# Two groups of four narrow attention heads in one output buffer, and one values matmul for narrow and wide heads

### What is the reference?

```
# L0, stage a
attn = softmax(einsum('bhcn,bhcm->bhnm', q, k) * SCALE)      # 8 heads, 16 channels each
out  = einsum('bhnm,bhcm->bhcn', attn, v).reshape(b, c, h, w)
x    = x + einsum('oc,bchw->bohw', proj_w, out) + proj_b
...
# L2, stage c
standard_out = 8 heads of 16 channels, values enc @ wv.T
parts        = 2 heads of 64 channels, values enc @ wv0.T and enc @ wv1.T
combined     = concatenate([standard_out, multi_out], -1)    # 256 channels
fused        = silu(combined @ ff_w1.T + ff_b1) @ ff_w2.T + ff_b2
```

### Which lines change?

The second S group's heads get their 16 output rows in the rows that the first group leaves free. Its values stand in columns 16 to 31 of a head's 32, with the ones in column 0, so its output goes through a buffer of its own, `late`, from which four DMAs (`move`) copy rows 16 to 31 of each head into the first group's `osb`, after the first group's row of sums has been read from there. Both groups then have one `norm` and one projection matmul with full weights. The projection goes in two pieces of 512 columns instead of four of 256. In stage c `v` makes narrow and wide values in one matmul of 256 columns, in two steps (slots begin + 4 and begin + 6); `vd` is gone as a step, and three copies on DVE spread the result. Stage a's `v` keeps its matmul and has two copies for one.

```diff
-            piece(ahead + (begin + 4 if mixed else 2) + i, "v", b, i)
+            piece(ahead + (begin + 4 + i * 2 if mixed else 2 + i), "v", b, i)
         if mixed:
-            for i in range(2):
-                piece(ahead + begin + 6 + i, "vd", b, i)
...
+            if g == 1:
+                add(done + 0.05, "move", b)
             add(done + 3.2, "wide", b, g)
-            add(done + 4.7, "norm", b, g)
+            if g:
+                add(done + 4.7, "norm", b, g)
         done = start + size + (13 if mixed else 9)
-        for i in range(4):
-            piece(done + i, "proj", b, i)
+        for i in range(2):
+            piece(done + 2 * i, "proj", b, i)
...
+        home = lambda p, g: late if g == 1 else osb[p][g // 2]
+        sum_row = lambda g: 0 if g == 1 else HD
...
+                if kind == "move":
+                    sp.wait_ge(sums_in, 16 * (number(b, 0) + 1))
+                    sp.wait_ge(evacuated, evac_n["evac", b, 1, 1])
+                    for h in range(4):
+                        rows = slice(32 * h + HD, 32 * h + 32)
+                        sp.dma_start(osb[p][0][rows, :], late[rows, :]).then_inc(moved, 16)
...
-                    if j:
-                        sp.wait_ge(norm_done, j)
+                    normed = n_out * b + (g == 2)
+                    if normed:
+                        sp.wait_ge(norm_done, normed)
                     if groups[g].kind == "S":
                         for h in range(n):
                             src = scratch["inverse"][j % 2][h:h + 1, :].to_broadcast([rows, N])
-                            sp.dma_start(wide[width * h:width * h + rows, :], src).then_inc(wide_ready, 16)
+                            at = width * h + HD * g
+                            sp.dma_start(wide[at:at + rows, :], src).then_inc(wide_ready, 16)
...
                 if kind == "norm":
...
+                    else:
+                        pool.wait_ge(moved, 64 * (b + 1))
-                    nc.gpsimd.tensor_tensor(osb[p][g][:, :], osb[p][g][:, :], wide[:, :], ALU.mult).then_inc(norm_done, 1)
+                    nc.gpsimd.tensor_tensor(mine[:, :], mine[:, :], wide[:, :], ALU.mult).then_inc(norm_done, 1)
...
-                        mm = nc.tensor.matmul(slot[:, 0, P * c:P * c + P], xin[:, at:at + P], W[kind], start=True, stop=True)
+                        first = v_wide * c
+                        mm = nc.tensor.matmul(slot[:, first // 512, first % 512:first % 512 + v_wide], xin[:, at:at + P], W["v"],
+                                              start=True, stop=True)
...
-                    pe.wait_ge(norm_done, n_g * (b + 1))
-                    for g in range(n_g):
-                        mm = nc.tensor.matmul(slot[:, 0, 0:256], W["proj"][g], osb[p][g][:, cut], start=(g == 0), stop=(g == n_g - 1))
+                    pe.wait_ge(norm_done, n_out * (b + 1))
+                    for i in range(n_out):
+                        mm = nc.tensor.matmul(slot[:, 0, :], W["proj"][i], half_of(osb[p][i], step[2]), start=(i == 0), stop=(i == n_out - 1))
...
                 if kind == "evac":
+                    if g == 1:
+                        if b:
+                            act.wait_ge(moved, 64 * b)
+                            act.wait_ge(sums_in, 16 * (number(b - 1, g) + 1))
...
+                    by_chunk = flat(slot)[:, 0:4 * v_wide].rearrange("p (c w) -> p c w", c=4)
+                    if mixed:
+                        nc.vector.tensor_copy(vd[p][:, blocks, :], by_chunk[:, :, P:2 * P])
+                    nc.vector.tensor_copy(vs[p][:, blocks, 0:4, 0:16], by_chunk[:, :, 0:64].rearrange("p c (h d) -> p c h d", d=HD))
+                    nc.vector.tensor_copy(vs[p][:, blocks, 4:8, 16:32],
+                                          by_chunk[:, :, 64:128].rearrange("p c (h d) -> p c h d", d=HD)).then_inc(mr_free, 1)
...
-def padded_heads(w):
+def paired_heads(w):
-    t = np.zeros((2, 4, 32, w.shape[0]), w.dtype)
-    t[:, :, :HD] = w.T.reshape(2, 4, HD, w.shape[0])
-    return t.reshape(2, P, w.shape[0])
+    return w.T.reshape(2, 4, HD, w.shape[0]).transpose(1, 0, 2, 3).reshape(P, w.shape[0])
```

More of the change, by code:

```diff
@@ L173, in attend @@
     st_n = numbered(steps, qk=1, dqk=1, score=2)
-    mr_n = numbered(steps, bound=1, v=1, vd=1, pair=1, turn=1, dsum=1, proj=1)
+    mr_n = numbered(steps, bound=1, v=1, pair=1, turn=1, dsum=1, proj=1)
     pv_n = numbered(steps, pv=1)
@@ L199, in attend @@
         e = [sb(f"e{i}", [P, 4, 512]) for i in range(4)]
-        osb = [[sb(f"osb{p}{g}", [P, N]) for g in range(n_g)] for p in range(2)]
+        n_out = n_g - 1
+        osb = [[sb(f"osb{p}{i}", [P, N]) for i in range(n_out)] for p in range(2)]
+        late = sb("late", [P, N])
         mx = [sb(f"mx{p}", [P, 2, 2, KC, 2]) for p in range(2)]
@@ L235, in attend @@
         sums_in, inverse_ready, inverse_stored = sem("sums_in"), sem("inverse_ready"), sem("inverse_stored")
-        wide_ready, norm_done, stored = sem("wide_ready"), sem("norm_done"), sem("stored")
+        wide_ready, norm_done, stored, moved = sem("wide_ready"), sem("norm_done"), sem("stored"), sem("moved")
         block = ctx.enter_context(nc.Block())
+        home = lambda p, g: late if g == 1 else osb[p][g // 2]
+        sum_row = lambda g: 0 if g == 1 else HD
         n_loads = 2 if mixed else 1
         n_s = 1 + mixed
+        v_wide = 2 * P if mixed else P
         set_of = lambda b: 0 if most is not None else b
@@ L260, in _ @@
                     if b:
-                        sp.wait_ge(mr_full, max(mr_n[kind, b - 1, 1] for kind in (("v", "vd") if mixed else ("v",))))
+                        sp.wait_ge(mr_full, mr_n["v", b - 1, 1])
                         sp.wait_ge(st_full, max(st_n[kind, b - 1, 1, 1] for kind in (("qk", "dqk") if mixed else ("qk",))))
@@ L266, in _ @@
                 if kind == "residual" and res is not None and b < NB:
-                    sp.wait_ge(mr_free, mr_n["proj", b - 1, 3])
+                    sp.wait_ge(mr_free, mr_n["proj", b - 1, 1])
                     sp.dma_start(res[:, :], res_in[b]).then_inc(res_loaded, 16)
@@ L309, in _ @@
                         sp.wait_ge(evacuated, evac_n["evac", b, g, 1])
-                        sp.dma_start(sums_t[j % 2][:, :], osb[p][g][16:P:32, :]).then_inc(sums_in, 16)
+                        sp.dma_start(sums_t[j % 2][:, :], home(p, g)[sum_row(g):P:32, :]).then_inc(sums_in, 16)
                     else:
@@ L340, in _ @@
                 if kind == "store":
-                    sp.wait_ge(mr_free, mr_n["proj", b, 3])
+                    sp.wait_ge(mr_free, mr_n["proj", b, 1])
                     sp.dma_start(out[b], y[:, :]).then_inc(stored, 16)
@@ L397, in _ @@
                     g = step[2]
-                    j = number(b, g)
+                    mine = osb[p][g // 2]
                     pool.wait_ge(wide_ready, wide_n[b, g])
@@ L484, in _ @@
                         if half == 0:
-                            pe.wait_ge(mr_free, mr_n["v" if width == 32 else "vd", b, 1])
+                            pe.wait_ge(mr_free, mr_n["v", b, 1])
                         k = evac_n["evac", b, g, half]
@@ L547, in _ @@
                     g, half = step[2:]
-                    if b > 1:
-                        act.wait_ge(mr_full, mr_n["proj", b - 2, 3])
+                    if g == 1:
+                        if b:
+                            act.wait_ge(moved, 64 * b)
+                            act.wait_ge(sums_in, 16 * (number(b - 1, g) + 1))
+                    elif b > 1:
+                        act.wait_ge(mr_full, mr_n["proj", b - 2, 1])
                     act.wait_ge(pv_done, pv_n["pv", b, g, half, KC - 1])
-                    nc.scalar.activation(half_of(osb[p][g], half), po, ACT.Copy).then_inc(evacuated, 1)
+                    nc.scalar.activation(half_of(home(p, g), half), po, ACT.Copy).then_inc(evacuated, 1)
         @block.vector
@@ L558, in _ @@
             for p in range(2):
-                nc.vector.memset(vs[p][:, :, :, 16:32], 0.0)
+                nc.vector.memset(vs[p][:, :, 0:4, 16:32], 0.0)
+                nc.vector.memset(vs[p][:, :, 4:8, 0:16], 0.0)
                 nc.vector.memset(negm[p][:, :], 0.0)
@@ L582, in _ @@
             for p in range(2):
-                nc.vector.memset(vs[p][:, :, :, 16:17], 1.0).then_inc(const_ready, 1)
+                nc.vector.memset(vs[p][:, :, 0:4, 16:17], 1.0)
+                nc.vector.memset(vs[p][:, :, 4:8, 0:1], 1.0).then_inc(const_ready, 1)
             if mixed:
@@ L623, in _ @@
                     nc.vector.tensor_copy(reach[:, :], slot[:, 0, 0:n_w]).then_inc(mr_free, 1)
-                if kind in ("v", "vd"):
+                if kind == "v":
                     blocks = slice(4 * step[2], 4 * step[2] + 4)
@@ L674, in _ @@
                 if kind == "proj":
-                    cut = slice(256 * step[2], 256 * step[2] + 256)
                     if step[2] == 0:
@@ L682, in _ @@
                     if final == "bias":
```

(20 more changed lines are left out.)

10 lines of the change are left out of this document (2 added, 8 removed).

### Where does the old version spend its time?

The page is one execution under the profiler, slowest core; times in us unless marked ns, Lnnn a source line. Parts: engine busy times, 40 slices in busy tenths (PEclk is TensorE's granted clock), DMA queues, the critical chain, the costliest instruction groups (busy, mean ns, idle before and its releaser), DMA issues. The chain is left out here.

```text
span 4975.6 us, 70697 instructions
## 1 busy us (share of the span) xinstructions
PE 4325.8 (87%) x26514; PEld 1326.0 (27%) x26514; DVE 3676.5 (74%) x4195; ACT 3120.4 (63%) x5565; POOL 1629.0 (33%) x894
## 2 busy tenths in 40 slices
PE   3989999999997767399999999999999999678888
PEld 1222222222221643122222222222222222223332
DVE  6999899989992347677777777777777777278774
ACT  1888788887885325177766666666777666434443
POOL 1111111111110013133344444444334443346666
PEclk7999999999996887599999999999999999889999
DMA  2212213212211224211111111011111110111211
GB/s 60 53 42 67 49 42 68 51 44 63 51 38 35 68 76 169 68 36 44 42 44 44 40 40 35 22 44 44 44 42 44 44 36 13 39 52 66 72 57 54
DMA packets 140187, 253.74 MB, mean 51 GB/s; under 512 B 56144, under 2 KB 56144, under 8 KB 139728
## 3 DMA queue, kind: packets, MB, share of 16 engines
q1 hardware_dynamic: 139856, 249.35, 18.5%
HBM read 155.27 MB, written 85.13 MB: 48 GB/s over the span
## 5 line engine op out<-in xcount | busy, mean ns | idle before, releaser
L640 DVE TENSOR_REDUCE c_mx<-banks 128x2 f32<-128x1024 f32 x1280 | 1536.5, 1223 | 535.8 <-PE banks L452 333.7
L545 ACT ACTIVATE c_e<-banks 128x512 f32<-128x512 f32 x2560 | 1387.8, 595 | 686.9 <-PE banks L478 325.1
L640 DVE TENSOR_REDUCE a_mx<-banks 128x2 f32<-128x1024 f32 x1024 | 1220.4, 1222 | 154.5 <-PE banks L444 141.1
L545 ACT ACTIVATE a_e<-banks 128x512 f32<-128x512 f32 x2048 | 1110.7, 595 | 270.1 <-PE banks L468 251.7
L493 PE MATMUL banks<-a_e,a_vs 128*32 128x512 f32 x4096 | 569.5, 629 | 0.0
L493 PE MATMUL banks<-c_e,c_vs 128*32 128x512 f32 x4096 | 546.4, 605 | 0.0
L395 POOL TENSOR_TENSOR c_esum<-c_e,c_esum 128x1024 f32<-128x1024 f32 x224 | 527.0, 2353 | 41.3 <-ACT c_e L545 21.8
L444 PE MATMUL banks<-a_stack 48*128 48x512 f16 x2048 | 391.1, 393 | 108.6 <-DVE a_mx L640 67.7
L444 PE MATMUL banks<-c_stack 48*128 48x512 f16 x2048 | 385.3, 393 | 89.1 <-DVE c_mx L640 65.7
L468 PE MATMUL banks<-a_stack 50*128 50x512 f16 x2048 | 409.5, 396 | 48.0 <-ACT a_e L545 42.1
L468 PE MATMUL banks<-c_stack 50*128 50x512 f16 x2048 | 398.8, 386 | 24.2 <-ACT c_e L545 18.1
(11 more groups left out here) (314 smaller groups left out, 4876.1 us busy)
## 6 DMA issues: line engine op xcount, KB each, us to landing
a_stack<-q_halves SPq DMA_DIRECT2D x96, 128.0 KB, 3.4
a_stack<-k_halves SPq DMA_DIRECT2D x96, 128.0 KB, 6.9
c_stack<-q_halves SPq DMA_DIRECT2D x96, 128.0 KB, 4.4
c_stack<-k_halves SPq DMA_DIRECT2D x96, 128.0 KB, 5.8
a_res<-in_x SPq DMA_DIRECT2D x16, 512.0 KB, 4.2
a_xin<-in_x SPq DMA_DIRECT2D x16, 512.0 KB, 4.5
q_halves<-a_parts SPq DMA_DIRECT2D x16, 512.0 KB, 3.0
k_halves<-a_parts SPq DMA_DIRECT2D x16, 512.0 KB, 2.8
```

Source lines behind the costliest of these rows:

```text
L545: nc.scalar.activation(e[q % 4][:, 2 * i + h, :], bank_of(n - 1 + h), ACT.Exp).then_inc(st_free, 1)
L640: nc.vector.tensor_reduce(mx[j % 2][:, :, i, qc, half], slot[:, :, :], AX.X, ALU.max).then_inc(mr_free, 1)
```

### How fast was the old version?

| what | value |
|---|---|
| median of 3 runs | 4960.7 us (4957.57 to 4984.99) |
| profiled execution: span from first to last instruction | 4975.6 us |
| PE busy in the span | 4325.8 us (87%) |
| DVE busy | 3676.5 us (74%) |
| ACT busy | 3120.4 us (63%) |
| POOL busy | 1629.0 us (33%) |
| time that DMA packets took, share of 16 engines | 18.5% |

### What happened to the run time?

The edit saved 1.6% of the run time.

The changed kernel takes 4884.15 us (median of 4 runs, 4876.84 to 4894.81), the kernel before, beside it, 4959.17: ratio 0.9836, 95% interval 0.981 to 0.9861. The medians lie 75 us apart; the ratio makes it 1.6% or 81 us (69 to 94). Forecast were 4896 us, a range of 4868 to 4935, and 65 us, so the gain is somewhat larger than forecast. The profiled execution is the slowest of the four.

A forecast was written before the change was run, and what follows sets the result against it. PE was taken to bound stage c and no engine stage a, with pieces lengthening PE's slots. Projections 32.4 + 28.8, values 0 and ends 4 made 65 us off 4960.7: 4896 us, range 4868 to 4935.

The forecast's parts named there:

- Projection, stage a: Stage a's projection slots: two stay at 3.47 us, two fall to 2.39; gain 2.16 us an image, 32.4 us.
- Rival 1: Projection slots: what lighter slots win is paid back on DVE, giving 4927 us; chance 0.15.
- Rival 3: Whole images: a DVE and ACT chain sets the pace, only the ends' 4 us are won, 4957 us; chance 0.06.
- Projection, stage c: Stage c's projection slots: two grow to 4.21 us, two fall to 2.39; gain 1.92 us an image, 28.8 us.
- Values: Values pieces: PE's saving in stage c is taken up by DVE's copies and waits; counted as nothing.
- Moves: SP's queue behind the second group's sums: four DMAs lie in the wait for the inverse, delaying nothing.
- Rival 4: PE's wait for the norm at the projection: late moves stall every image, 4986 us at 6 us; chance 0.06.
- Ends: Projections standing alone after each stage's last image: fewer columns, 2 us less each, 4 us.
- The sum: Whole kernel: 32.4 + 28.8 + 0 + 4 = 65 us, or 1.31%, giving 4896 us.
- rival 2: Stage c's values slots: new waits bring a lower-clock spell into each image, 37.5 us back, 4933 us; chance 0.09.

The follow-up runs named there:

- e2: Changed kernel with its projection again in four pieces of 256 columns, groups still merged: 4933.59 us, ratio 0.9947 to the kernel before.
- e4: Changed kernel plus four extra pieces an image, each a 2-column matmul and copy that nothing reads: 4975.4 us, ratio 1.0004 to the kernel before.
- e3: Kernel before with its projection in two pieces of 512 columns, nothing merged and no moves: 4955.28 us, ratio 0.9971.
- e1: Changed kernel with stage c's values apart again, two narrow and two wide pieces: 4883.34 us, ratio 0.984 to the kernel before.
- e8: e7's edit, plus stage c's values pieces put between wide pairs and the image's load moved along: 4865.88 us, ratio 0.9783 to the kernel before.
- e5: Changed kernel with the four moves placed behind the reads into `wide`: 4891.63 us, ratio 0.9843 to the kernel before.
- e6: Changed kernel with the four moves 2.5 slots later still than in e5: 4950.49 us, ratio 0.9975 to the kernel before.
- e7: Changed kernel with DVE's `reach`, which the small `bound` matmul needs, one slot earlier in stage a: 4882.76 us, ratio 0.9822 to the kernel before.

### Why was the prediction right?

**Projection, stage a: right by the slot, 2.0 to 2.1 us an image for 2.16.** The prediction kept 3.47 us because the next pair waits for the reduction before the piece; e2 and e4 show that wait with 0.70 and 0.38 us of matmuls in place of 1.13. So the gain comes from two pieces less, 2 x 1.08, and the merge only makes a piece of 512 columns short enough to stay under the round trip (e2, e3). DVE's copy came out at 751 ns for 745, and the slot behind the piece is still 2.39 us. Rival 1 falls by that. Rival 3 falls by the images' lengths.

**Projection, stage c: right, PE's own time.** Four slots of 3.78 us became two of about 4.2 and two of 2.4, with pieces of 1.98 (forecast 1.92, at the most 2.12): 134.82 against 137.0, of which the values have 0.15. So the projection gives 2.0 us an image for a forecast 1.92. (Its low bound, from pieces of 2.12 and slots of 2.66, should read 0.98 and not 0.92; the range hardly moves.)

**Values: right at about nothing** (e1), and the waits for DVE stood where they were named, behind the three copies. The two slots came out at 7.01 us for 6.9, and the next two at 6.71 for 6.94. e8 shows that some 0.4 us a piece went with the place and not with the work.

**Moves: right in the margin, mis-sized in the issue.** SP spends 2.46 us on them, not 1.76, inside the wait for the inverse. Behind the `wide` reads they still cost nothing (e5). Rival 4's mechanism is real: e6 brought it about in stage a, where moves behind the stack's loads are both issued later and land in 6.6 us instead of 2.4.

**Ends: 4 us forecast,** 3.07 + 1.51 = 4.6 on PE. Here the size is partly luck: the earlier trace rows show matmuls at the lower clock for part of the time, and the prediction took no account of it.

**The sum.** By stretches at like clocks (full images at 1.00, last images and ends at about the same lower clock before and after): stage a 13 full images x (90.7 - 88.73) = 25.6, the fourteenth 84.0 - 82.0 = 2.0, the fifteenth 71.3 - 70.7 = 0.6, the end 3.1; stage c 13 full images 28.2, then 127.4 - 125.3 = 2.0, 108.2 - 106.4 = 1.8, and the end 1.5: 64.8 us for 65. That the two agree so closely is luck: stage a gave 28 for 32, stage c 32 for 29, and the misses cancel. The two repeated runs differ by 82.0. Of the other 17 us, 17 lie in the full images of stage a before, nearly all of them spells (1196.4 us for 13, where 13 x 90.7 is 1179.1; after, 1153.7, where 13 x 88.73 is 1153.5); 8 are lost again since the last image after ran at the lower clock for part of its time (78.3 us, where the first trace after has 70.7); some 8 lie in stretches that the change does not touch and in the tail of stage c. The first pair of traces, 82.6 us apart, shares it out otherwise: its full images of stage a differ by 21.4 us only (1192.9 against 1171.5), since there the changed kernel has a spell in 12 of 13 and the kernel before in 9, and the last image, at a clock of 0.63 before and 0.93 after, gives 21.6. The prediction had put no clock into its sum; its 90.7 us is one of four images of stage a without a spell. Where rival 2 feared spells, in stage c, one image of 13 in the first trace has one (136.8 us), and not at the values slots; it is stage a that has them, in both kernels.

**What stays open: why a spell comes.** The same wait of 1.66 + 0.69 us stands in the image of 592.1 us above, which runs at 1.00, and in every full image of the repeated run, none of which has a spell. Shortening its longest part did not end the spells (e7). The Trainium skill's page "TensorE: Matmul & The Clock Gate", section "Why this matters for your kernels", ties a fall to idle gaps; the spells here do follow the largest gap of an image, but the gap alone does not decide. So the 10 to 16 us of gain beyond the forecast are put down, by where they lie in each pair of traces, to the clock and to stretches that the change does not touch. Whether the change makes spells rarer is not shown: of two traces of the changed kernel one has 12 in 13 images and one none.

### What carries over to other kernels?

When a matmul piece shares a ring of two PSUM slots with a stream of matmuls that another engine empties, count its price in round trips of that ring, not in columns: here 1.08 us for 0.4 to 1.1 us of work. So make pieces fewer and fill them up to the round trip, and put them where the stream uses the ring least. Where PE is busy all the time, as in stage c, its instructions are the price, and merging them pays by itself.

### What was not expected of the hardware?

Spells at the lower granted clock cost stage a 0.9 to 2.5 us in an image, and a last image 21 us (92.3 against 71.3 in the same kernel). Moves from SBUF to SBUF on 16 partitions of 4 KB take SP 2.46 / 4 = 0.62 us each to issue, where a read from DRAM into `wide` takes 1.76 / 4 = 0.44. They land in 2.4 us (median), but behind the stack's loads in 6.6 (e6).
